# Reordering VectorE's step and spreading the block transfers over three queues in a 64-wide attention layer

## The chip, the cores and the metric

The kernel runs on one core of one Trainium2 chip. A core has five engines that run side by side, each taking its instructions in order: TensorE (PE in the profile, with its weight loads as PEld), VectorE (DVE), ScalarE (ACT), GpSimd (POOL) and SyncE (SP), which here only issues DMA transfers. They wait for one another through semaphores. The metric is the device time of one execution in microseconds (us). The kernel before took 3064.7 us, the median of three runs (3063.34 to 3066.4).

## The reference, cut to what matters

The program is a stack of four attention and feed-forward layers on four batches of 512 tokens with 256 features, in float32. The change is within the second attention layer, L1x, alone: 16 heads, each 64 wide.

```
def _L1_xattn_ref(q, k, v, ...):        # q is the layer-normed x, k and v are the context
    q = (q @ w_q + b_q)  -> [4, 16 heads, 512, 64]
    k = (k @ w_k + b_k), v = (v @ w_v + b_v)   likewise
    p = softmax(q @ k^T / 8)            # [4, 16, 512, 512]
    o = (p @ v) -> [4, 512, 1024] @ w_o + b_o
    return layernorm(o) * ln_g + ln_b   # x = x + this
```

## The kernel before, in words

`wide_attention` works in 32 groups, G: a group g is one pair of heads of one batch, 8 groups to a batch. A group has four steps t = 0 to 3, one for each tile of 128 query rows, so there are 128 steps n = 4g + t. Every engine has its own loop over n, written out by hand, and all run at once; what one engine's step n holds is fixed by the order of its code.

For one query tile (two heads at once) the chain is: scores on TensorE (L1301, 128 x 2 x 512 into one of two PSUM buffers), negated row maxima on VectorE (`maxima`, L1450), exponentials with row sums on ScalarE (`exponents`, L1394, two instructions), reciprocal of the sums on VectorE (`inverse`, L1455), scaling on ScalarE (`share`, L1402), and a transposition in 32 x 32 blocks on VectorE (`turn`, L1463). Scores run two steps ahead: step n of TensorE begins with the scores of n + 2, step n of VectorE has the maxima of n + 2 and the turn of n.

Two steps make a half group k = 0 to 63. Its turned blocks have to be brought to other partitions: of 16 block pairs (i, kb), GpSimd copies the four with i = kb (L1380), and SyncE issues the other twelve as transfers of 64 KB (L1362). They may start when the half group is turned and when the values' product of group g - 2 has freed the target (`wait_turned`). The turn of half group k waits until the transfers of k - 2 have landed (`wait_moved`), since it writes over their source.

Two groups later TensorE takes the product with the values (`weigh`, L1316: three of four parts in its step t = 0, the last in t = 1), VectorE copies it out of PSUM (`keep`, L1467), and TensorE adds the product with the output weights to four output tiles in PSUM over the eight groups of a batch (`put_out`, L1288, in its steps t = 2 and 3). The first `put_out` of a new batch clears two tiles at a time (L1286) and waits until VectorE has read the old ones (`out_tile`, L1473, L1476, L1477). Later `ask_spread` and `renew` (L1480, L1486, L1488, L120) apply the layer norm.

The projections share one PSUM bank, `aux`: values of a later batch at TensorE's t = 1 (L1276, read by VectorE's `values`, L1440), keys of group g + 2 at t = 2 (L1268, read by `take_key`, L1446), and the queries of group g + 2 at t = 3 (L1268, read by ScalarE). Each waits for the reader of the one before it. Values are projected in the groups 2 to 25, keys in the groups 4 to 29 (the first six come from an earlier stage), queries up to group 29.

Of the kernel before, what the change touches and what calls it, by code (L numbers as in the profile page):

```python
# [25 lines left out]
B, S, D = 4, 512, 256  # L26
N = B * S
NT = N // P
TB = S // P
# [1138 lines left out]
def wide_attention(c, names, early):  # L1168
# [8 lines left out]
    tag = "L1x_"  # L1177
    dk, HD, HP = 64, 1024, 8
    G = B * HP
    U = G * TB  # L1180
# [3 lines left out]
    with ExitStack() as ctx:  # L1184
# [30 lines left out]
        out = c.ps(ctx, tag + "out_acc", [P, TB, D], F32)  # L1215
# [8 lines left out]
        moved = [[c.sem(f"{tag}p_moved{i}{half}") for half in range(2)] for i in range(2)]  # L1224
        zero_set = c.sem(tag + "zero_set")
        MOVES = QB * (QB - 1)

        def value_at(g):

            return HP + g - 2 if g >= 2 and HP + g - 2 < B * HP else None  # L1230

        def key_at(g):

            return g + 2 if NK <= g + 2 < G else None
# [7 lines left out]
        def wait_moved(eng, k):  # L1242

            g, half = divmod(k, 2)
            eng.wait_ge(moved[g % 2][half], 16 * MOVES * (g // 2 + 1))
            eng.wait_ge(stayed, QB * (k + 1))

        def block_rows(i, k, kb):

            return blocks[QB * 8 * i:QB * 8 * (i + 1), k % 2, TB * kb:TB * (kb + 1), :]  # L1250

        def turned_rows(i, k, kb):

            g, half = divmod(k, 2)
            return pT[QB * 8 * kb:QB * 8 * (kb + 1), g % 2, half, i, :, :]

        def wait_turned(eng, k):
            g = k // 2
            eng.wait_ge(turned, 2 * k + 2)
            wait_pos(eng, w_done, g - 1)  # L1260

        with nc.Block() as block:
# [92 lines left out]
            @block.sync  # L1355
            def _(sp):
                for k in range(2 * G):
                    wait_turned(sp, k)
                    for i in range(QB):
                        for kb in range(QB):  # L1360
                            if i != kb:
                                sp.dma_start(turned_rows(i, k, kb), block_rows(i, k, kb)  # L1362
                                             ).then_inc(moved[k // 2 % 2][k % 2], 16)

            @block.gpsimd
            def _(pool):
                nc.gpsimd.memset(zero[:], 0.0).then_inc(zero_set, 1)
                pool.wait_ge(later_loaded, 64)
                for b in range(B):
                    at = c.x[:, b * TB:(b + 1) * TB, :]  # L1370
                    nc.gpsimd.tensor_tensor(at, at, lnb[:].unsqueeze(1).to_broadcast([P, TB, D]), ALU.add
                                            ).then_inc(x_ready, 1)
                for k in range(2 * G):
                    wait_turned(pool, k)
                    for i in range(QB):
                        if k == 0 and i == 0:
                            pool.wait_ge(x_ready, B)
                        else:
                            pool.wait_ge(stayed, QB * k + i)
                        nc.gpsimd.tensor_copy(turned_rows(i, k, i), block_rows(i, k, i)).then_inc(stayed, 1)  # L1380

            @block.scalar
            def _(act):
                def query(g, bank):
                    act.wait_ge(q_done, g + 1)
                    nc.scalar.activation(qT[:, g % 2, :], bank[:], ACT.Identity, bias=bqs[:, g % HP:g % HP + 1],
                                         scale=0.125).then_inc(q_ready, 1)

                def exponents(n):
                    act.wait_ge(m_done, n + 1)  # L1390

                    wait_pos(act, turned, n - 2)
                    for h in range(2):
                        nc.scalar.activation(p[:, n % 3, h, :], s[:, n % 2, h, :], ACT.Exp,  # L1394
                                             bias=nmax[:, n % 4, h:h + 1], accum_out=den[:, n % 4, h:h + 1]
                                             ).then_inc(e_done, 1)

                def share(n):
                    act.wait_ge(rd_done, n + 1)
                    act.wait_ge(e_done, 2 * n + 2)  # L1400
                    for h in range(2):
                        last = nc.scalar.activation(p[:, n % 3, h, :], p[:, n % 3, h, :], ACT.Copy,  # L1402
                                                    scale=rden[:, n % 4, h:h + 1])
                    last.then_inc(sc_done, 1)

                def inverse_spread(b):
                    act.wait_ge(ln_asked, b + 1)
                    nc.scalar.activation(lnv[:], vare[:], ACT.Ln).then_inc(ln_done, 1)
                    act.wait_ge(ln_done, b + 1)
                    nc.scalar.activation(rstd[:], lnv[:], ACT.Exp, scale=-0.5).then_inc(rstd_done, 1)  # L1410

                nc.scalar.preload_act_table_set("natural_log_exp_and_others")
                query(0, aux)
                query(1, op)
                exponents(0)
                exponents(1)
                share(0)
                for n in range(U):
                    g, t = divmod(n, TB)
                    if n + 2 < U:  # L1420
                        exponents(n + 2)
                    if t == 3 and g + 2 < G:
                        query(g + 2, aux)
                    if n + 1 < U:
                        share(n + 1)
                    if g >= HP and g % HP == 6 and t == 0:
                        inverse_spread(g // HP - 1)
                inverse_spread(B - 1)

            @block.vector  # L1430
            def _(dve):
# [11 lines left out]
                def take_key(g):  # L1443
                    dve.wait_ge(k_done, g - NK + 1)
                    to, bank = blocks_first(kT[:, g % NK, :], aux[:])
                    nc.vector.tensor_scalar(to, bank, bqk[:, 1, g % HP:g % HP + 1], None, ALU.add).then_inc(k_ready, 1)  # L1446

                def maxima(n):
                    dve.wait_ge(s_done, n + 1)
                    nc.vector.tensor_reduce(nmax[:, n % 4, :], s[:, n % 2, :, :], AX.X, ALU.max, negate=True  # L1450
                                            ).then_inc(m_done, 1)

                def inverse(n):
                    dve.wait_ge(e_done, 2 * n + 2)
                    nc.vector.reciprocal(rden[:, n % 4, :], den[:, n % 4, :]).then_inc(rd_done, 1)  # L1455
# [9 lines left out]
                def keep(g):  # L1465
                    dve.wait_ge(w_done, g + 1)
                    nc.vector.tensor_copy(oT[:, g % 2, :].rearrange("p (s t i b) -> p s i t b", s=2, t=2, i=QB),  # L1467
                                          op[:].rearrange("p (s i t b) -> p s i t b", s=2, t=2, i=QB)).then_inc(oT_copied, 1)

                def out_tile(j, bank):  # L1470
                    t = j % TB
                    dve.wait_ge(out_done, j // 2 + 1)
                    ins = nc.vector.tensor_tensor(ob[:, t, :], bank, bo[:], ALU.add)  # L1473
                    ins.then_inc(out_read, 1)
                    dve.wait_ge(out_read, j + 1)
                    link(nc.vector.bn_stats(st6[:, t, :], ob[:, t, :]))  # L1476
                    link(nc.vector.bn_aggr(mv[:, t, :], st6[:, t, :]))  # L1477
# [17 lines left out]
                dve.wait_ge(later_loaded, 64)  # L1495
                for n in range(U + 2 * TB):
                    g, t = divmod(n, TB)
                    if n + 1 < U:
                        inverse(n + 1)
                    if t == 2 and value_at(g) is not None:  # L1500
                        values(value_at(g), aux)
                    if n + 2 < U:
                        maxima(n + 2)
                    if n < U:
                        turn(n)
                    if t == 2 and key_at(g) is not None:
                        take_key(g + 2)
                    if t == 1 and g >= 2:
                        keep(g - 2)
                    b, r = divmod(n - 2 * TB, HP * TB)  # L1510
                    if b >= 1 and r < TB:
                        out_tile((b - 1) * TB + r, out[:, r, :])
                    b, r = divmod(g, HP)
                    if b >= 1 and r == 6 and t == 0:
                        ask_spread(b - 1)
                    if 1 <= b < B and (r, t) in ((6, 2), (6, 3), (7, 0), (7, 1)):
                        renew((b - 1) * TB + ((6, 2), (6, 3), (7, 0), (7, 1)).index((r, t)))
# [2005 lines left out]
```

## Time and profile before

| what | value |
|---|---|
| median of three runs | 3064.7 us |
| profiled execution: time, span | 3059.11 us, 3057.3 us |
| the loop of this layer in the span | 667 to 1212 us |
| TensorE busy over the span | 2619.8 us (86%) |
| VectorE, ScalarE, GpSimd busy | 63%, 57%, 33% |
| block transfers L1362 | 768, 64.0 KB each, 2.0 us from issue to landing |

The shares over the span mix eight stages. The stage in question is read from views cut to 667 to 1212 us. Busy time of TensorE comes from modelled ends of pipelined matmuls, so the distances between starts are the safer numbers. An idle time in brackets at the end of a timeline row is the idle time before that instruction, with what ended it.

### The profile page before, as it was taken

What the parts mean: (1) busy time and instruction counts of PE and PEld (TensorE: products, weight loads), DVE (VectorE), ACT (ScalarE), POOL (GpSimd) and SP (SyncE); (2) the same over time, 40 slices, a digit from 0 to 9 for tenths busy, and PEclk for the clock granted to TensorE, in tenths of its full rate; (3) what the DMA queues carried; (4) which work ended last, traced back from release to release, by engine and by line L of the source; (5) the groups of instructions that cost most, each with busy time, mean ns of one, the idle gap of its engine ahead of it and who ended that gap; (6) DMA issues with size and microseconds to landing.
All of it is one profiled execution on the core that took longest, in us unless ns stands there. A gap on an engine that the chain in (4) does not pass through costs nothing. (4 is left out here: it accounts for less than half of the span.)

```text
span 3057.3 us, 42417 instructions
## 1 busy us (share of the span) xinstructions
PE 2619.8 (86%) x13706; PEld 1425.3 (47%) x13804; DVE 1934.4 (63%) x4645; ACT 1739.1 (57%) x2858; POOL 1013.1 (33%) x1215
## 2 busy tenths in 40 slices
PE   7899979959999985677799899999868888888887
PEld 4233348933333332234233458998624444444552
DVE  6777661157777875224688630111789999999963
ACT  3566521137666773111477533332269999999953
POOL 4100020033222331111200040000568888888840
PEclk9899989979999997887799999999969999999998
DMA  5211145624444443993222266997420000100011
GB/s 172 59 49 55 45 179 206 244 79 102 102 95 95 101 95 99 419 422 140 81 61 60 66 246 236 347 344 267 139 73 22 16 24 22 29 22 18 18 31 45
DMA packets 198699, 376.17 MB, mean 123 GB/s; under 512 B 41680, under 2 KB 140752, under 8 KB 175312
## 3 DMA queue, kind: packets, MB, share of 16 engines
q1 hardware_dynamic: 183248, 348.28, 35.0%
q0 software_dynamic: 4608, 12.59, 1.3%
q10 hardware_dynamic: 10624, 12.58, 1.2%
q8 instruction: 112, 1.84, 0.2%
q14 instruction: 107, 0.88, 0.1%
HBM read 273.71 MB, written 49.15 MB: 106 GB/s over the span
## 5 line engine op out<-in xcount | busy, mean ns | idle before, releaser
L3261 DVE TENSOR_TENSOR_SCAN L3x_behind<-L3x_first_exp,L3x_beside_scan 128x513 f32<-128x513 f32 x256 | 309.4, 1209 | 0.0
L3141 POOL TENSOR_TENSOR L3x_fade<-L3x_behind,L3x_apart 128x1024 f32<-128x1024 f32 x128 | 280.5, 2191 | 71.0 <-DVE L3x_behind L3261 47.5
L1380 POOL COPY L1x_probs_T<-L1x_probs_blocks 32x512 f32<-32x512 f32 x256 | 157.3, 614 | 352.7 <-DVE L1x_probs_blocks L1463 340.8
L1394 ACT ACTIVATE L1x_probs<-L1x_scores,L1x_neg_max 128x512 f32<-128x512 f32 x256 | 173.7, 683 | 133.8 <-DVE L1x_neg_max L1450 133.3
L3179 ACT ACTIVATE L3x_first_exp<-L3x_scores,L3x_nm 128x512 f32<-128x512 f32 x256 | 226.1, 883 | 9.8 <-DVE L3x_nm L3253 9.7
L3207 ACT ACTIVATE L3x_probs_T<-L3x_probs_tp 128x512 f32<-128x512 f32 x256 | 202.3, 791 | 13.0 <-PE L3x_probs_tp L3069 12.8
L813 DVE CUSTOM_DVE_ANT_0 L0x_masked_scores<-L0x_s,L0x_mask_q 128x512 f32<-128x512 f32 x256 | 167.0, 685 | 60.7 <-issue 54.0
L1727 ACT ACTIVATE L2f_hiddenT<-L2f_hidden_ps,L2f_b1s 128x128 f32<-128x128 f32 x312 | 97.8, 364 | 184.2 <-PE L2f_hidden_ps L1662 184.0
L3187 ACT ACTIVATE L3x_fade<-L3x_fade,L3x_rl 128x512 f32<-128x512 f32 x256 | 197.8, 934 | 0.0
L1450 DVE TENSOR_REDUCE L1x_neg_max<-L1x_scores 128x2 f32<-128x1024 f32 x128 | 155.8, 1218 | 64.3 <-PE L1x_scores L1301 64.3
L808 DVE TENSOR_REDUCE L2x_neg_max<-L2x_s 128x1 f32<-128x512 f32 x256 | 164.7, 686 | 43.2 <-PE L2x_s L704 43.0
L3253 DVE TENSOR_REDUCE L3x_nm<-L3x_scores 128x1 f32<-128x512 f32 x256 | 172.9, 675 | 18.4 <-remote 17.0
L890 ACT ACTIVATE L0x_probs_T<-L0x_s 128x1024 f32<-128x1024 f32 x128 | 131.0, 1024 | 93.7 <-PE L0x_s L729 84.8
L1463 DVE STREAM_TRANSPOSE L1x_probs_blocks<-L1x_probs 128x1024 f32<-128x1024 f32 x128 | 158.2, 1236 | 37.3 <-DMA L1x_probs_T<-L1x_probs_blocks 18.8
L3132 POOL TENSOR_SCALAR L3x_fade<-L3x_fade 128x1024 f32<-128x1024 f32 x64 | 177.9, 2780 | 5.5 <-ACT L3x_fade L3199 0.2
L3279 DVE CUSTOM_DVE_ANT_0 L3x_fade<-L3x_fade,L3x_scores_again 128x512 f32<-128x512 f32 x256 | 173.7, 679 | 6.3 <-issue 6.3
L3045 PE MATMUL L3x_scores<-L3x_k_stack,L3x_q_stack 96*128 96x512 bf16 x256 | 104.3, 408 | 80.8 <-ACT L3x_first_exp L3179 77.7
L3066 PE MATMUL L3x_probs_tp<-identity,L3x_fade 128*128 128x128 f32 x1024 | 159.7, 279 | 12.1 <-POOL L3x_neg_max_parts L3150 9.1
L1402 ACT ACTIVATE L1x_probs<-L1x_probs,L1x_recip_den 128x512 f32<-128x512 f32 x256 | 169.7, 714 | 0.7 <-DVE L1x_recip_den L1455 0.7
L3066 PEld LDWEIGHTS L3x_probs_tp<-identity,L3x_fade 128*128 128x128 f32 x1024 | 128.5, 144 | 73.4 <-POOL L3x_neg_max_parts L3150 26.9
L890 ACT ACTIVATE L2x_probs_T<-L2x_s 128x1024 f32<-128x1024 f32 x128 | 130.9, 1024 | 46.7 <-PE L2x_s L726 45.2
L1301 PE MATMUL L1x_scores<-L1x_k_T,L1x_q_T 64*128 64x512 f32 x512 | 148.8, 660 | 9.9 <-ACT L1x_probs L1394 9.9
(547 smaller groups left out, 5994.7 us busy)
## 6 DMA issues: line engine op xcount, KB each, us to landing
L1x_probs_T<-L1x_probs_blocks SPq DMA_DIRECT2D x768, 64.0 KB, 2.0
L2f_w1s<-in_L_w SPq DMA_DIRECT2D x39, 1024.0 KB, 7.8
L2f_w2s<-in_L_w SPq DMA_DIRECT2D x39, 1024.0 KB, 6.2
L1f_w1s<-in_L_w SPq DMA_DIRECT2D x32, 1024.0 KB, 18.4
L1f_w2s<-in_L_w SPq DMA_DIRECT2D x32, 1024.0 KB, 12.2
L0f_w1s<-in_L_w SPq DMA_DIRECT2D x16, 1024.0 KB, 6.2
L0f_w2s<-in_L_w SPq DMA_DIRECT2D x16, 1024.0 KB, 5.2
L0x_q_stack<-L0x_q_parts SPq DMA_DIRECT2D x96, 64.0 KB, 2.6
```

What stands on the lines that cost most here:

```text
L890: nc.scalar.activation(pT[:, i, 2 * j:2 * j + 2, :], s2[:, j, :, :], ACT.Exp).then_inc(p_done, 1)
L1394: nc.scalar.activation(p[:, n % 3, h, :], s[:, n % 2, h, :], ACT.Exp, bias=nmax[:, n % 4, h:h + 1], accum_out=den[:, n % 4, h:h + 1]).then ...
L1402: last = nc.scalar.activation(p[:, n % 3, h, :], p[:, n % 3, h, :], ACT.Copy, scale=rden[:, n % 4, h:h + 1])
L3066: nc.tensor.matmul(tp[:, t % 2, kt, :], fz[:, f, kt * P:(kt + 1) * P], c.ident[:], start=(kt == 0), stop=False, is_transpose=True)
L3132: nc.gpsimd.tensor_scalar(fz[:, f:f + 2, 0:S], fz[:, f:f + 2, 0:S], 1e-5, None, ALU.max).then_inc(clip2_done, 1)
L3141: nc.gpsimd.tensor_tensor(fz[:, f:f + 2, :], bs[:, fb:fb + 2, 0:S], w, ALU.mult).then_inc(y_done, 1)
L3179: nc.scalar.activation(ex[:, t, 1:S + 1], sA[:, t % 2, :], ACT.Exp, bias=nm1[:, f:f + 1]).then_inc(e_done, 1)
L3187: nc.scalar.activation(fz[:, f, 0:S], fz[:, f, 0:S], ACT.Ln, scale=rl[:, f:f + 1]).then_inc(ln_done, 1)
L3207: nc.scalar.activation(pT[:, i % 4, :, t * P:(t + 1) * P], tp[:, t % 2, :, :], ACT.Exp).then_inc(p_done, 1)
L3253: nc.vector.tensor_reduce(nm1[:, f:f + 1], sA[:, t % 2, :], AX.X, ALU.max, negate=True).then_inc(m_done, 1)
L3261: nc.vector.tensor_tensor_scan(bs[:, f, :], ex[:, t, :], beside[:, 0:1].to_broadcast([P, S + 1]), 0.0, ALU.add, ALU.bypass).then_inc(f_don ...
L3279: nc.vector.tensor_tensor_reduce(fz[:, f, 0:S], fz[:, f, 0:S], sB[:, t % 2, :], 1.0, -3e38, ALU.mult, ALU.max, mx2[:, f:f + 1]).then_inc(s ...
```

## The change

VectorE's step n changes its order. Before: `inverse(n+1)`, `values` (t = 2), `maxima(n+2)`, `turn(n)`, `take_key` (t = 2), `keep` (t = 1), an output tile. After: `maxima(n+2)`, `inverse(n+1)`, `keep` (t = 1), `values` (t = 2), `take_key` (t = 3), `turn(n)`, output tiles. The four output tiles of a finished batch were read in the four steps of group 8b + 2; now two are read in the last step of group 8b + 1, one in each of the two steps behind. GpSimd issues two of the twelve transfers of every half group, (0, 1) and (1, 0), ahead of its copies. Of the last half group ScalarE issues six.

```
+        pool_moved = [c.software_sem(f"{tag}p_pool_moved{half}") for half in range(2)]
+        by_pool = ((0, 1), (1, 0))
+        by_act = ((0, 2), (0, 3), (1, 2), (1, 3), (2, 0), (2, 1))
...
-            eng.wait_ge(moved[g % 2][half], 16 * MOVES * (g // 2 + 1))
+            eng.wait_ge(moved[g % 2][half], 16 * (MOVES - len(by_pool)) * (g // 2 + 1))
+            eng.wait_ge(pool_moved[half], 16 * len(by_pool) * (g + 1))
...
-                            if i != kb:
+                            last_by_act = k == 2 * G - 1 and (i, kb) in by_act
+                            if i != kb and (i, kb) not in by_pool and not last_by_act:
                                 sp.dma_start(turned_rows(i, k, kb), block_rows(i, k, kb)
...
                     wait_turned(pool, k)
+                    for i, kb in by_pool:
+                        pool.dma_start(turned_rows(i, k, kb), block_rows(i, k, kb)).then_inc(pool_moved[k % 2], 16)
...
+                wait_turned(act, 2 * G - 1)
+                for i, kb in by_act:
+                    act.dma_start(turned_rows(i, 2 * G - 1, kb), block_rows(i, 2 * G - 1, kb)
+                                  ).then_inc(moved[(G - 1) % 2][1], 16)
...
                     g, t = divmod(n, TB)
+                    if n + 2 < U:
+                        maxima(n + 2)
                     if n + 1 < U:
                         inverse(n + 1)
+                    if t == 1 and g >= 2:
+                        keep(g - 2)
                     if t == 2 and value_at(g) is not None:
                         values(value_at(g), aux)
-                    if n + 2 < U:
-                        maxima(n + 2)
+                    if t == 3 and key_at(g) is not None:
+                        take_key(g + 2)
                     if n < U:
                         turn(n)
-                    if t == 2 and key_at(g) is not None:
-                        take_key(g + 2)
-                    if t == 1 and g >= 2:
-                        keep(g - 2)
-                    b, r = divmod(n - 2 * TB, HP * TB)
-                    if b >= 1 and r < TB:
-                        out_tile((b - 1) * TB + r, out[:, r, :])
+                    b, r = divmod(n - 2 * TB + 1, HP * TB)
+                    if 1 <= b < B and r < 3:
+                        for t_out in ((0, 1), (2,), (3,))[r]:
+                            out_tile((b - 1) * TB + t_out, out[:, t_out, :])
```

## Rows read from the trace of the kernel before

**Rows 1.** Windows: us, busy of PE, PEld, DVE, ACT, POOL, then PEclk, DMA share, GB/s.

```profile
667.00:729.13 62.13, 50.58 (x148) 17.14 (x147) 43.02 (x55) 46.60 (x105) 23.27 (x31) 0.84 0.35 82
729.13:1086.86 357.73, 345.21 (x1147) 127.22 (x1148) 278.43 (x381) 250.32 (x558) 108.31 (x177) 0.99 0.42 99
866.00:912.10 46.10, 46.10 (x156) 16.97 (x154) 37.27 (x52) 32.93 (x74) 14.87 (x24) 1.00 0.43 101
1086.86:1151.55 64.69, 56.20 (x194) 21.18 (x195) 48.11 (x68) 44.76 (x100) 19.28 (x32) 0.97 0.40 94
1127.60:1172.00 44.40, 37.81 (x138) 13.55 (x136) 34.50 (x48) 32.29 (x75) 14.87 (x24) 1.00 0.44 102
1151.55:1212.40 60.85, 33.61 (x121) 13.42 (x120) 34.97 (x64) 20.56 (x48) 12.61 (x20) 0.83 0.30 71
```

**Rows 2.** Timeline, 900 to 917 us: start, length, engine, line, what.

```profile
900.66 1.13 PE L1301 MATMUL L1x_scores<-L1x_k_T,L1x_q_T 64*128 64x512 f32 x4
900.73 0.14 DVE L1455 RECIPROCAL L1x_recip_den<-L1x_den 128x2 f32<-128x2 f32 x1
900.79 0.67 DVE L1440 TENSOR_TENSOR L1x_v_even<-L1x_aux,L1x_bv 128x512 f32<-128x512 f32 x1
...
901.84 1.22 DVE L1450 TENSOR_REDUCE L1x_neg_max<-L1x_scores 128x2 f32<-128x1024 f32 x1 [0.38 <-PE L1x_scores L1301]
...
902.68 1.88 PE L1268 MATMUL L1x_aux<-context_T,L1x_wk 128*128 128x512 f32 x4
902.98 1.23 DVE L1463 STREAM_TRANSPOSE L1x_probs_blocks<-L1x_probs 128x1024 f32<-128x1024 f32 x1
...
904.50 1.13 PE L1301 MATMUL L1x_scores<-L1x_k_T,L1x_q_T 64*128 64x512 f32 x4
904.60 0.75 DVE L1446 TENSOR_SCALAR L1x_k_T<-L1x_aux,L1x_bqk 128x512 f32<-128x512 f32 x1 [0.40 <-PE L1x_aux L1268]
...
908.33 1.13 PE L1301 MATMUL L1x_scores<-L1x_k_T,L1x_q_T 64*128 64x512 f32 x4
...
916.10 1.13 PE L1301 MATMUL L1x_scores<-L1x_k_T,L1x_q_T 64*128 64x512 f32 x4
```

**Rows 3.** Timeline of PE, 916 to 922 us.

```profile
919.54 1.98 PE L1268 MATMUL L1x_aux<-context_T,L1x_wk 128*128 128x512 f32 x4 [1.12 <-DVE L1x_v_even L1440]
921.46 1.13 PE L1301 MATMUL L1x_scores<-L1x_k_T,L1x_q_T 64*128 64x512 f32 x4
```

**Rows 4.** Timeline of SP: the whole layer, and 771.6 to 786.7 us.

```profile
678.19 514.36 SPq L1362 DMA_DIRECT2D L1x_probs_T<-L1x_probs_blocks  x768
...
771.63 15.10 SPq L1362 DMA_DIRECT2D L1x_probs_T<-L1x_probs_blocks  x24
```

**Rows 5.** Timeline, 826 to 852 us: a new batch's first output products.

```profile
841.97 0.39 PE L1286 MATMUL L1x_out_acc<-L1x_zero,identity_bf 128*128 128x512 bf16 x1 [3.66 <-DVE L1x_out_biased L1473]
...
843.11 3.53 PE L1268 MATMUL L1x_aux<-L1x_x_normed_T,L1x_wq 128*128 128x512 f32 x4
```

**Rows 6.** Waits in 668 to 1215 us: who waited for whom, us in total, times, longest.

```profile
PE L1x_out_acc L1286 <- DVE L1x_out_biased L1473: 10.9, 3, 3.7
```

**Rows 7.** Timeline, 1172 to 1202 us: the end of the layer.

```profile
1178.08 2.37 DVE L1463 STREAM_TRANSPOSE L1x_probs_blocks<-L1x_probs 128x1024 f32<-128x1024 f32 x2 [0.42 <-issue]
...
1194.14 5.55 PE L1316 MATMUL L1x_o_acc<-L1x_probs_T,L1x_x_normed 128*64 128x512 f32 x16 [7.37 <-issue]
```

**Rows 8.** Timeline of PE, 1112 to 1133 us.

```profile
1129.76 1.13 PE L1288 MATMUL L1x_out_acc<-L1x_wo,L1x_o_T 128*128 128x256 f32 x4 [0.99 <-DVE L1x_o_T L1467]
```

**Rows 9.** Issues elsewhere: one GpSimd line, one ScalarE transfer.

```profile
L1874 POOL DMA_INDIRECT L0f_disp<-L0f_x_normed,L0f_slot_put x16: 959/963/1222, 437.9 to 457.1; - x16
...
12.34 0.43 ACTq L101 DMA_DIRECT2D x_resident<-in_x  x1
```

**Rows 10.** Timeline of DVE, 1164 to 1166 us.

```profile
1164.07 0.44 DVE L1486 SCALAR_TENSOR_TENSOR L1x_out_biased<-L1x_out_biased,L1x_out_mv,L1x_ln_g 128x256 f32<-128x256 f32 x1
...
1165.41 0.15 DVE L1455 RECIPROCAL L1x_recip_den<-L1x_den 128x2 f32<-128x2 f32 x1
```

## The prediction

> **What bounds the kernel now.** I read the windows of this layer first. In three groups of heads out of one batch TensorE is busy for 46.10 of 46.10 us at the full clock, while VectorE has 37.27 and ScalarE 32.93 [rows 1]. The timeline then shows what that means: the scores start at 900.66, 904.50, 908.33 and, one group after the first, at 916.10 [rows 2]. A group takes 15.44 us, and TensorE's starts follow one another without a hole. So in the middle of the layer TensorE is the bound, and whatever delays it there is added to the end.
>
> The second limit is close behind. SyncE issues 24 transfers in 15.10 us without a pause, 0.63 us each, so a half group of twelve takes 7.55 us, and two of them 15.1 us, beside TensorE's 15.44 [rows 4]. Over the layer an issue takes 514.36 / 768 = 0.67 us, holes included. SyncE decides where TensorE has less to do: while the queue fills at the start, and in the last groups.
>
> TensorE does stall at three kinds of places. At three batch edges it waits for VectorE to read the old output tiles, 10.9 us in all [rows 6]. At the end it waits 7.37 us for the last transfers [rows 7]. And now and then VectorE copies the values late; then TensorE idles for 1.12 us in front of its key projection [rows 3]. This last kind is rare now.
>
> **The change part by part.** I go by the stretches of the windows view [rows 1], with the profiled execution of 3059.11 us as the base.
>
> *Maxima first, values behind them.* In its step t = 2 TensorE issues the scores, the output product and the key projection; the last may not start before `values` has emptied the aux bank. Before, VectorE runs `values` at 900.79, ahead of the maxima, and TensorE's key projection starts at 902.68, 2.02 us after the scores, with no wait [rows 2]. After, VectorE must take the maxima of these same scores first. They start 901.84 - 900.66 = 1.18 us behind the scores, the next VectorE instruction starts 902.98 - 901.84 = 1.14 later, the one behind the reciprocal 900.79 - 900.73 = 0.06 later, and `values` takes 0.67 [rows 2]. That is 3.05 us. The projection starts some 0.06 later, and the next scores 921.46 - 919.54 = 1.92 behind it [rows 3]: 5.03 us in place of 904.50 - 900.66 = 3.84. The stall is 1.19 us, about the size that happened once by itself [rows 3]. It comes in each group that has both projections, 4 to 25: 22 x 1.19 = 26.2 us.
>
> *Keys one step later.* `take_key` ran at 904.60, as soon as the projection ended, and the query projection behind it never waited. Now it stands in the step t = 3, behind the maxima of the scores that TensorE issues just ahead of the query projection. The same sum, with 0.75 for `take_key`: 1.18 + 1.14 + 0.06 + 0.75 + 0.06 + 1.92 = 5.11 in place of 908.33 - 904.50 = 3.83 [rows 2, 3]: 1.28 us in the groups 4 to 29, 26 x 1.28 = 33.3 us. Nothing on TensorE can slip in ahead of the waiting projection, as its order is fixed; queued behind it are the next scores, and for these wait the maxima, the exponentials and the next turn. ScalarE and VectorE have the room (71% and 81% busy in the full stretch) but no way to give it back.
>
> *Output tiles sooner.* The first two tiles are read three steps ahead of the clearing matmul that needs them, the last one two steps ahead, so all three waits of the edges go [rows 6]. The wait of 3.66 us also left the clock low: the query projection behind it took 3.53 us where 1.88 is usual [rows 2, 5]. An edge is thus worth 3.66 + 1.65 = 5.3 us and something for the VectorE delays around it. I don't add this; I price the stretches by full groups.
>
> *Stretch 729 to 1087 us (groups 4 to 25).* It takes 357.73 us for 22 x 15.44 = 339.7 us of packed work; the 18.0 us between are two edges and SyncE's lateness. After: 22 x (15.44 + 1.19 + 1.28) = 394.0, and some 1 us for the clearing matmuls: 395.0. That is **+37.3 us**.
>
> *Stretch 1087 to 1152 us (groups 26 to 29).* Without the 1.92 us of values a group packs into 13.52 us. It takes 64.69 for four, with an edge and with SyncE's 15.1 per group. `keep` now runs ahead of `turn`, which ends the 0.99 us wait of the output product each group has [rows 8]. After: 4 x (13.52 + 1.28) + 0.5 = 59.7: **-5.0 us**.
>
> *Transfers from GpSimd.* SyncE's ten take 6.3 us per half group, 12.6 per group. GpSimd is free for this: 14.87 of 46.10 us [rows 1]. A transfer from GpSimd isn't in this layer's trace; the nearest row has 0.96 us for an issue [rows 9]. Bounds: 0.4 us, as a ScalarE issue [rows 9], and 2.0, twice the row. I take 0.96, hidden at either end: two issues and four copies of 0.62 (14.87 us in 24 pieces, rows 1) fill 3.3 to 6.5 of the 8.9 us that a half group will take. Where TensorE is the bound this gives nothing. From 678 to 729 us SyncE sends seven half groups; each shortens by 1.27 us, 8.9 at most, nothing at least (TensorE's own work, at a clock of 0.84, fills much of it). I take **-7 us**, since the turns there wait for transfers nearly every second step.
>
> *The end, from 1151.55.* Here VectorE replaces SyncE as the limit: a step of it has some 2.6 us (1.14 and 0.06 and a turn of 1.23, with small waits), and in four steps 1165.41 - 1164.07 = 1.34 more for `renew` [rows 2, 10]. Put one behind the other from the scores at 1151.55 on, with ScalarE's steps between, the last turn ends some 26.4 us later, now 28.9: 2.4 us sooner. Now the last turn ends at 1180.45 and the values' product starts at 1194.14, 13.7 us later, as SyncE still has two half groups to send [rows 7]. After, SyncE has no backlog and four to send, ScalarE six, GpSimd two: 6 x 0.63 = 3.8, and 2.0 to land, rounded up to 6.3 us. That saves 7.4: **-9.8 us** in all, between 5 and 11.
>
> **Sum:** 37.3 - 5.0 - 7.0 - 9.8 = +15.5 us, 3074.6 for the profiled execution. That one lies 5.6 us under the median, so the median forecast is 3064.7 + 15.5 = **3080 us**. Errors: 0.2 us in a stall is 10 us over 48 of them, the start 0 to -9, the end 5 to 11. The likeliest case's own range is 3068 to 3094.
>
> Does it help at all to issue from more queues? The DMA engines are at a share of 0.43 in the full stretch [rows 1], while SyncE issues without a hole [rows 4]: the queue's issue time is what is scarce. The Trainium skill (DMA: Bandwidth & Descriptors, Issuing engines are not separate DMA queues) says that issuing from several engines saves only the sequencer's time and that this is usually small beside the transfer. By it the -7 and most of the -9.8 would be gone. The trace speaks against that here.
>
> **Rivals.**
> *Faster.* The two waits cost nothing, because TensorE's apparent fullness hides slack and the late copies fit in it. Then the middle stretch goes to 340.7 (-17), the next to 54.6 (-10), with -7 and -9.8: 3064.7 - 43.9 = 3021. If half of the stalls stays, 3021 + 28 = 3049. Against it stand the measured 1.12 us idle and the 5.36 us between scores at the one late copy [rows 3]. It decides if the added waits come to under 0.9 us each on average (44 us over 48). Chance 0.15.
> *Clock.* The stalls lower TensorE's clock as the 3.66 us hole did, which cost 1.65 us more [rows 5]. Twice per group would be 48 x 1.65 = 79, once 26 x 1.65 = 43: 3123. Against it: behind the 1.12 us hole the projection ran at 1.92, and in 1127 to 1172 TensorE is busy for 37.81 of 44.40 us, about what I expect, at a clock of 1.00 [rows 1, 3]. Chance 0.08.
> *Transfers no faster.* The six of ScalarE and the two of GpSimd land as late as SyncE's did, because GpSimd issues late or the engines share: the start and the end gain nothing, 3080 + 15 = 3095. Chance 0.08.
> *A wash.* Stalls smaller than summed and gains at their upper ends, within 6 us of before. Chance 0.09.
> The forecast has 0.60.
>
> **How the numbers follow.** 0.2% is 6 us, about what a measurement here can tell from none. Faster: 0.15 and a little of the wash's edge, 0.16; same 0.10; slower 0.74. The range leaves out the faster rival and the clock's: 3055 to 3104.
>
> **What would show it.** In the changed profile's waits, TensorE before L1268 should wait some 26 times for the key copy and 22 times for the values copy, near 1 us each, where both are a few us in all now; scores in a full group should lie near 3.8, 4.0, 5.0 and 5.1 us apart, the group at 17.9; the waits of L1286 for the output tiles should be gone; SyncE should show holes of over 2 us between half groups; the hole ahead of the last values' product should be short. The forecast is wrong if a full group stays below 16.5 us, or if the clock in the middle stretch falls under 0.95.

## The result and the profile after

The changed kernel takes 3074.93 us (median of six runs, 3068.89 to 3077.44) against 3063.34 us before (median of six runs, the three of above and three more, 3059.31 to 3066.4). The ratio is 1.0035, with a 95% interval of 1.0024 to 1.0047: it is slower by 7 to 14 us. The medians are 11.6 us apart. The profiled execution has a span of 3072.0 us, 14.7 more than before; that difference is the larger one because the profiled execution of the kernel before, at 3059.11 us, was faster than any of these six. Forecast were 3080 us, 15.5 more than before.

The windows view of the changed kernel, cut at the same scores as in [rows 1] (columns: us, busy of PE, PEld, DVE, ACT, POOL, then PEclk, DMA share, GB/s):

```profile
667.00:724.33 57.33, 50.07 (x150) 16.84 (x148) 43.11 (x55) 46.78 (x107) 30.64 (x45) 0.85 0.40 94
724.33:1118.71 394.38, 351.95 (x1149) 122.72 (x1148) 274.34 (x384) 251.03 (x558) 150.47 (x266) 1.00 0.39 89
1118.71:1178.37 59.66, 55.48 (x196) 20.07 (x195) 46.66 (x66) 45.31 (x100) 27.26 (x49) 1.00 0.46 105
1178.37:1228.00 49.63, 32.05 (x121) 13.02 (x120) 34.11 (x62) 19.95 (x45) 16.67 (x29) 0.87 0.34 81
```

The groups 4 to 25 grew from 357.73 to 394.38 us, and each of the other three stretches shrank. TensorE is busy for 352 of the 394 us, where it was for 345 of 358. VectorE and ScalarE work as long as before. So of the 36.7 us that were added 29.9 are idle time of TensorE in this view (12.5 before, 42.4 now), and the other 6.7 are longer busy times by modelled ends. The waits view says for whom TensorE is idle (who waited for whom, line, us in total, times, longest; values have two names, as the batches alternate between two tiles):

```profile
PE L1x_aux L1272 <- DVE L1x_k_T L1457: 25.6, 26, 1.2
PE L1x_aux L1272 <- DVE L1x_x_normed L1451: 13.3, 14, 1.2
PE L1x_aux L1272 <- DVE L1x_v_even L1451: 7.7, 8, 1.2
```

The key projection waits 14 + 8 = 22 times for the values copy, the query projection 26 times for the key copy: 46.6 us, 0.97 us each. The output tiles no longer stand in the list of TensorE's waits, where they had 10.9 us [rows 6]. The timeline of TensorE shows one of the waits for the key copy and what it does to the distance of the scores:

```profile
916.13 1.13 PE L1305 MATMUL L1x_scores<-L1x_k_T,L1x_q_T 64*128 64x512 f32 x4
917.19 1.13 PE L1292 MATMUL L1x_out_acc<-L1x_wo,L1x_o_T 128*128 128x256 f32 x4
919.31 1.98 PE L1272 MATMUL L1x_aux<-L1x_x_normed_T,L1x_wq 128*128 128x512 f32 x4 [0.99 <-DVE L1x_k_T L1457]
921.22 1.13 PE L1305 MATMUL L1x_scores<-L1x_k_T,L1x_q_T 64*128 64x512 f32 x4
...
925.01 1.13 PE L1305 MATMUL L1x_scores<-L1x_k_T,L1x_q_T 64*128 64x512 f32 x4
...
928.99 1.13 PE L1305 MATMUL L1x_scores<-L1x_k_T,L1x_q_T 64*128 64x512 f32 x4
```

The step with the wait takes 5.09 us where it took 3.83 [rows 2]; the steps t = 0 and 1 take 3.79 and 3.98 as before. The idle time shown is 0.99 us, the loss 1.26: the projection takes 1.98 us where one without a wait takes 1.88, and in a packed step it starts 0.17 us before the modelled end of the output product (1.06 + 1.13 after the scores against 2.02 in [rows 2]). 0.99 + 0.10 + 0.17 is 1.26. Step t = 2, with the values, takes 5.03 us in most groups. A group is 17.88 us against 15.44.

SyncE has time now; in the groups 4 to 25 it pauses 43 times for over 1 us between two half groups, 37 times for over 2 us:

```profile
911.36 18.39 SPq L1367 DMA_DIRECT2D L1x_probs_T<-L1x_probs_blocks  x21
```

That is 0.88 us per transfer, holes included, where 24 in a row took 0.63 each [rows 4]. At the end of the layer (timeline of all engines, 1180 to 1232 us) the last values' product starts 7.1 us after the last turn has ended (1204.96), where it was 13.7 [rows 7]:

```profile
1203.71 1.25 DVE L1474 STREAM_TRANSPOSE L1x_probs_blocks<-L1x_probs 128x1024 f32<-128x1024 f32 x1 [0.26 <-ACT L1x_probs L1409]
1204.99 3.81 ACTq L1437 DMA_DIRECT2D L1x_probs_T<-L1x_probs_blocks  x6
1205.25 0.98 POOL L1381 DMA_DIRECT2D L1x_probs_T<-L1x_probs_blocks  x2 [0.43 <-DVE L1x_probs_blocks L1474]
...
1212.08 3.65 PE L1320 MATMUL L1x_o_acc<-L1x_probs_T,L1x_x_normed 128*64 128x512 f32 x16 [1.24 <-issue]
```

### The profile page after: what moved, and what is told of

It is laid out like the page before. It is cut to its first block and busy times, and to the rows that moved or that the text cites. A ratio compares the mean times of both kernels' runs of the same rounds, so it can differ in the third digit from the quotient of the medians.

```text
span 3072.0 us, 42607 instructions
## 1 busy us (share of the span) xinstructions
PE 2626.5 (85%) x13804; PEld 1415.7 (46%) x13804; DVE 1923.6 (63%) x4645; ACT 1739.9 (57%) x2858; POOL 1072.6 (35%) x1343
## 5 line engine op out<-in xcount | busy, mean ns | idle before, releaser
L1381 POOL DMA_DIRECT2D L1x_probs_T<-L1x_probs_blocks x128 | 63.1, 497 | 302.3 <-DVE L1x_probs_blocks L1474 302.3
L1474 DVE STREAM_TRANSPOSE L1x_probs_blocks<-L1x_probs 128x1024 f32<-128x1024 f32 x128 | 157.7, 1232 | 4.7 <-issue 2.3
L890 ACT ACTIVATE L2x_probs_T<-L2x_s 128x1024 f32<-128x1024 f32 x128 | 130.9, 1024 | 48.0 <-PE L2x_s L726 46.6
```

The source lines that it names most:

```text
L890: nc.scalar.activation(pT[:, i, 2 * j:2 * j + 2, :], s2[:, j, :, :], ACT.Exp).then_inc(p_done, 1)
```

## The experiments

The theory: the change is two changes. Spread queues, an earlier `keep` and earlier output tiles give back some 40 us; the copies out of the shared bank, now behind the maxima, cost nearly 60. The rival: the copies could be early or late without much difference, and something else (the queues, VectorE's load) sets the time. A second rival is TensorE's clock.

Beside the times I give the length of the layer in the profiled execution, from the first scores to the end of the last instruction that renews x (L1488, after the change L1499): 544.4 us before, 560.0 after. The lengths of stretches are distances between starts of scores in the timeline. Of the edits only the lines that matter are shown, and an `if` with its call stands in one line.

**Both copies back.** Values ahead of the maxima, keys behind the turn of t = 2. The edit moves `inverse` back ahead of the maxima too; the rest is as changed.

```
+                    if n + 1 < U:  inverse(n + 1)
+                    if t == 2 and value_at(g) is not None:  values(value_at(g), aux)
                     if n + 2 < U:  maxima(n + 2)
-                    if n + 1 < U:  inverse(n + 1)
                     if t == 1 and g >= 2:  keep(g - 2)
-                    if t == 2 and value_at(g) is not None:  values(value_at(g), aux)
-                    if t == 3 and key_at(g) is not None:  take_key(g + 2)
                     if n < U:  turn(n)
+                    if t == 2 and key_at(g) is not None:  take_key(g + 2)
```

> The change with the two copies out of the shared bank back where they were: values ahead of the maxima, keys at the end of step t = 2; the queues and the early output tiles stay. The theory of the two waits: all 48 waits of TensorE for these copies go (21.0 and 25.6 us of idle time in the changed kernel, some 0.1 us more each in the projection that starts cold), a full group falls from 17.88 to 15.44 us, and the time to 3075 - 57 = 3018 us, some 45 us under the kernel before. The rival, that the waits stand for slack that something else would use up (transfers or VectorE as the next limit), has under half of it back: over 3046 us, with a full group of 16.5 us or more.

3018.88 us (3017.98 to 3019.7), ratio to the kernel before 0.9866 (0.9849 to 0.9882). The layer takes 503.9 us, 56.1 less than in the changed kernel. The windows of this run:

```profile
725.31:1068.74 343.43, 340.95 (x1147) 126.04 (x1149) 278.75 (x382) 250.68 (x557) 149.99 (x264) 1.00 0.45 102
1068.74:1123.78 55.04, 54.49 (x194) 20.23 (x194) 47.13 (x68) 44.58 (x100) 27.26 (x48) 1.00 0.48 112
```

TensorE is busy for 340.95 of 343.43 us and then for 54.49 of 55.04. Of the 48 waits two are left, of 1.0 and 0.9 us for the values copy, in the groups 15 and 23 where VectorE also has the layer norm. Nothing else has taken up the time: the rival falls. Run again later it gave 3018.55 us, ratio 0.9861 (0.9845 to 0.9877).

> Both copies back, a second time, on the chip of these runs, as the base for the two runs that differ from it by a few us: 3019 us.

**One copy back at a time.**

```
+                    if t == 2 and value_at(g) is not None:  values(value_at(g), aux)
                     if n + 2 < U:  maxima(n + 2)
                     ...
-                    if t == 2 and value_at(g) is not None:  values(value_at(g), aux)
```

> The change with only the values copy back ahead of the maxima; keys stay in t = 3 behind them. If the two waits add up one by one: 22 x 1.19 = 26 us less than the change, 3049 us, and the waits of the key projection for the values copy gone while the 26 waits of the query projection for the key copy stay. If one stall only hides the other (the second takes up what the first gives back), the time stays within 8 us of 3075.

3049.82 us, ratio 0.9964 (0.9952 to 0.9976). The group is 16.70 us, of which 1.26 more than the packed 15.44. The waits view has this row:

```profile
PE L1x_aux L1272 <- DVE L1x_k_T L1457: 26.2, 26, 1.3
```

The values' waits went and the keys' stayed as they were. The other one:

```
-                    if t == 3 and key_at(g) is not None:  take_key(g + 2)
                     if n < U:  turn(n)
+                    if t == 2 and key_at(g) is not None:  take_key(g + 2)
```

> The change with only the key copy back behind the turn of t = 2; values stay behind the maxima. Key projection now ends 1.2 us later than in the kernel before, so the key copy is still read ahead of the query projection: 26 x 1.28 = 33 us less than the change, 3042 us. The rival: with the late values the key copy is late too, behind the next step's work, and less than 20 us comes back, over 3055 us.

3047.93 us, ratio 0.9956 (0.9941 to 0.9971). The group is 16.63 us, 1.19 above the packed one, as summed. The layer is 28.3 us shorter than the changed one (531.7 us), where 33 were expected. Most of the missing 5 us lies in the groups 15 and 23: there the key projection waits 2.1 us for the values in place of 1.2, and the groups take 17.80 and 19.42 us. VectorE has the layer norm of the batch before in these groups, and in the first of them its timeline has no idle time between the key copy at 906.95 and the values copy at 922.00. TensorE's timeline has the two waits:

```profile
922.72 1.98 PE L1272 MATMUL L1x_aux<-context_T,L1x_wk 128*128 128x512 f32 x4 [2.09 <-DVE L1x_v_even L1451]
...
1057.57 3.62 PE L1272 MATMUL L1x_aux<-context_T,L1x_wk 128*128 128x512 f32 x4 [2.08 <-DVE L1x_x_normed L1451]
```

Behind the second the granted clock was at its lower level of 1.2 GHz, and the projection took 3.62 us; behind the first, of the same size, it was not.

Together: 26.4 us for the values and 28.3 for the keys, 54.7 of the 56.1 us that both give. The waits add up, within 2 us.

**Step or place.** Both copies ahead of the maxima, the key copy still one step later than before.

```
+                    if t == 2 and value_at(g) is not None:  values(value_at(g), aux)
+                    if t == 3 and key_at(g) is not None:  take_key(g + 2)
                     if n + 2 < U:  maxima(n + 2)
                     ...
-                    if t == 2 and value_at(g) is not None:  values(value_at(g), aux)
-                    if t == 3 and key_at(g) is not None:  take_key(g + 2)
```

> The change with both copies ahead of the maxima in their steps: values first in t = 2, the key copy first in t = 3 (one step later than in the kernel before, but ahead of the maxima). It tells the place beside the maxima from the step: if only the place behind the maxima costs, there is no wait for either copy and the time is that of both copies back, about 3018 us, within 4 us. If taking the key a step later costs by itself, it is over 3030.

3022.29 us, ratio 0.9864 (0.9847 to 0.988), layer 505.3 us: the same as with both copies back (503.9, again 504.7), within the error. The step t = 3 costs nothing, and neither does the place of `inverse`, which stays behind the maxima here. What costs is the place behind the maxima, since these wait for scores that TensorE issues in the same step.

**The wait made longer.** The values copy one place later still, behind the turn.

```
-                    if t == 2 and value_at(g) is not None:  values(value_at(g), aux)
                     if t == 3 and key_at(g) is not None:  take_key(g + 2)
                     if n < U:  turn(n)
+                    if t == 2 and value_at(g) is not None:  values(value_at(g), aux)
```

> The change with the values copy one place later still, behind the turn of its step. If TensorE's wait simply is the time until VectorE reaches the copy, each of the 22 waits grows by one turn, 1.16 us: 3075 + 25 = 3100 us, full group 19.04 us. If there is slack in the loop, or the turn runs in the shade of something, under 3085.

3130.63 us, ratio 1.0226 (1.0209 to 1.0243): 56 us slower than the change, where 22 turns of 1.16 us make 25. TensorE's timeline and, below it, the window of the groups 4 to 25 show why:

```profile
923.99 3.33 PE L1272 MATMUL L1x_aux<-context_T,L1x_wk 128*128 128x512 f32 x4 [2.05 <-DVE L1x_v_even L1451]
```

```profile
727.47:1177.87 450.40, 382.74 (x1148) 130.28 (x1149) 273.68 (x384) 250.84 (x556) 150.44 (x266) 0.93 0.34 78
```

The hole grew from 0.95 to 2.05 us, as expected. But the projection behind it took 3.33 us in place of 1.98: the granted clock fell to its lower level of 1.2 GHz in 19 of the 22 groups, at the end of such a hole or behind it, and its mean over these groups is 0.93. Most groups take 20.7 us; the three without the lower clock take 19.0, the number expected. So the clock rival is a real mechanism. In the changed kernel it didn't act: there the clock is 1.00 over the groups 4 to 29, with 48 holes of about 1 us in them. The length of one hole doesn't settle it alone, as the two equal holes with only the key copy back show; what else decides is open.

**Order alone.** The kernel before with VectorE's new order only; its one queue and its late tiles stay.

```
+                    if n + 2 < U:  maxima(n + 2)
                     if n + 1 < U:  inverse(n + 1)
+                    if t == 1 and g >= 2:  keep(g - 2)
                     if t == 2 and value_at(g) is not None:  values(value_at(g), aux)
-                    if n + 2 < U:  maxima(n + 2)
+                    if t == 3 and key_at(g) is not None:  take_key(g + 2)
                     if n < U:  turn(n)
-                    if t == 2 and key_at(g) is not None:  take_key(g + 2)
-                    if t == 1 and g >= 2:  keep(g - 2)
```

> The kernel before with only VectorE's order (maxima first, keep sooner, values and keys behind); one queue of transfers, output tiles as before. The 48 waits come in full, 58 us; SyncE's 15.2 us per group no longer matter beside 17.9, which gives back about 5, and the start and the edges stay: 3063 + 50 = 3113 us. If the queues and tiles were needed for the stalls, or if the old kernel's limits hide them, under 3090.

3112.04 us, ratio 1.0163 (1.0146 to 1.018), layer 594.7 us, 50.3 more than before. The full group is 17.89 us, as in the changed kernel. The stalls need nothing of the rest of the change.

**Queues alone.** The kernel before with only the transfers spread over three engines.

```
+        pool_moved = [c.software_sem(f"{tag}p_pool_moved{half}") for half in range(2)]
+        by_pool = ((0, 1), (1, 0))
+        by_act = ((0, 2), (0, 3), (1, 2), (1, 3), (2, 0), (2, 1))
...
+                    for i, kb in by_pool:
+                        pool.dma_start(turned_rows(i, k, kb), block_rows(i, k, kb)).then_inc(pool_moved[k % 2], 16)
...
```

> The kernel before with only the transfers spread (GpSimd two of twelve, ScalarE six of the last half group); VectorE's order and the tiles as before. By the ledger: 5 us at the start, some 5 us of SyncE's lateness in the full groups, 8 to 10 at the end and a few in the groups 26 to 29, with the three edges left: 3063 - 19 = 3044 us. By the rule that issuing from other engines saves little: 3060 or more.

3041.88 us, ratio 0.9931 (0.9914 to 0.9948), layer 524.1 us, 20.4 less. It comes from the start (61.6 to 55.8 us), the full groups (357.7 to 354.3) and the end (60.4 to 49.7). The edges stay (the row of the waits view), and so does a wait that the groups 27 to 29 have for `keep`, the one of [rows 8] (the row of TensorE's timeline):

```profile
PE L1x_out_acc L1290 <- DVE L1x_out_biased L1484: 10.8, 3, 3.6
```

```profile
1109.44 1.13 PE L1292 MATMUL L1x_out_acc<-L1x_wo,L1x_o_T 128*128 128x256 f32 x4 [0.99 <-DVE L1x_o_T L1478]
```

With `keep` ahead of the turn (both copies back) these groups take 13.5 us, here 14.6.

**Tiles alone.** The kernel before with only the output tiles read sooner.

```
-                    b, r = divmod(n - 2 * TB, HP * TB)
-                    if b >= 1 and r < TB:  out_tile((b - 1) * TB + r, out[:, r, :])
+                    b, r = divmod(n - 2 * TB + 1, HP * TB)
+                    if 1 <= b < B and r < 3:
+                        for t_out in ((0, 1), (2,), (3,))[r]:  out_tile((b - 1) * TB + t_out, out[:, t_out, :])
```

> The kernel before with only the output tiles read sooner. Three holes of 3.66 us and their low clock go. If TensorE alone paced the layer, 3 x 5.3 to 6.8 us would come back: 3063 - 18 = 3045. My theory says that SyncE, which needs 7.6 us a half group and a pause of 4 to 5 us at each edge to catch up, then becomes the bound: 768 issues of 0.635 us and some 14 us of slow issues from 678 us on end at about 1180, 12 us sooner than now at most, so 3051 to 3055, with hardly a hole between half groups of transfers.

3045.21 us (3042.33 to 3051.3), ratio 0.9957 (0.9941 to 0.9972): 9 to 18 us less; in the profiled layer 14.7 less. That lies between the two expectations, the 18 us of TensorE alone and the 8 to 12 of SyncE's limit. The three edge groups gave 5.4, 5.0 and 5.1 us, and the groups 4 to 29 together 16.0; 1.3 of it were lost again at the end of the layer. There SyncE's limit shows:

```profile
678.05 498.68 SPq L1362 DMA_DIRECT2D L1x_probs_T<-L1x_probs_blocks  x768
```

768 transfers in 498.68 us are 0.649 each, against 514.36 before [rows 4], and no two of them start more than 1.9 us apart. SyncE issues without a rest, and the last two groups still wait for it (61.7 us from the scores of step 122 on, where the spread queues have 49.7). I had put the floor of the queue 3 us too high: the last issue ends at 1176.7, not at 1180. Tiles alone (-14.7) and queues alone (-20.4) sum to 35.1 us; in the run with both copies back, which has the earlier `keep` too, it is 40.5. `keep` was not run alone, so what of the other 5 us is its own, and what comes of tiles and queues together, is not shown; the 1 us in each of the groups 27 to 29 is the part that can be seen.

**ScalarE's share of the end.** Both copies back, but the last half group without ScalarE.

```
-        by_act = ((0, 2), (0, 3), (1, 2), (1, 3), (2, 0), (2, 1))
+        by_act = ()
```

> Both copies back, GpSimd's two transfers kept, but the last half group's other ten all from SyncE, none from ScalarE. The six issues of 0.63 us come behind SyncE's four: last landing 2.5 us later than ScalarE's were (3.81 us of issues in parallel), so 3019 + 3 = 3022 us. If the end's gain were ScalarE's doing as a whole, +8 or more, 3027.

3027.32 us, ratio 0.9887 (0.987 to 0.9903): 8.8 us over both copies back, as the rival said, with an error of some 5 us. In the profiled layer, from the scores of step 122 on, it is 5.5 us (55.1 against 49.6). The row of TensorE's timeline for the last values' product here, and the same product in the run with both copies back:

```profile
1164.14 4.99 PE L1320 MATMUL L1x_o_acc<-L1x_probs_T,L1x_x_normed 128*64 128x512 f32 x16 [5.39 <-issue]
```

```profile
1157.42 3.65 PE L1320 MATMUL L1x_o_acc<-L1x_probs_T,L1x_x_normed 128*64 128x512 f32 x16 [0.93 <-issue]
```

My 2.5 us had left out two things: the six issues stand in one queue behind the ten of the half group before and four of their own, so that the last one ends 4.0 us later than with both copies back; and with the hole of 5.39 us the clock falls, so that the product itself takes 4.99 us in place of 3.65. The other 3 us of the median lie outside the layer or within the error; that is open.

**A version that beats both.** Both copies back, and the layer norm of a finished batch spread over four groups.

```
-                    if b >= 1 and r == 6 and t == 0:  ask_spread(b - 1)
-                    if 1 <= b < B and (r, t) in ((6, 2), (6, 3), (7, 0), (7, 1)):  renew(...)
+                    if 1 <= b < B and r == 2 and t == 2:  ask_spread(b - 1)
+                    if 1 <= b < B and t == 0 and 3 <= r <= 6:  renew((b - 1) * TB + r - 3)
 ScalarE:
-                    if g >= HP and g % HP == 6 and t == 0:  inverse_spread(g // HP - 1)
+                    if g >= HP and g % HP == 2 and t == 3:  inverse_spread(g // HP - 1)
```

> Both copies back (as in the run of 3018.9 us), and the layer norm's work on a finished batch moved: asked for in group 8b + 2, and one renew of 1.34 us in the step t = 0 of the groups 8b + 3 to 8b + 6 in place of four in a row at 8b + 6 and 8b + 7. With the late values of group 8b + 7 gone (two such groups take 16.7 in place of 15.4 us) and the last two groups free of four renews where VectorE is the bound, 2.5 + 4 us come back: 3012 us. If the last groups are bound by ScalarE or the transfers instead, 3016.

3015.48 us (3011.52 to 3020.71), ratio 0.9853 (0.9834 to 0.9872). It beats the kernel before by 1.5%; against both copies back the intervals overlap, and the expected 3012 us were missed. In the profiled layer it is 502.0 us against 504.7 and 503.9. The 2.4 us of the full groups came (341.0 against 343.4 us). At the end only 1.6 came of 4, and the groups 27 and 29 lost as much (14.08 and 14.61 us in place of 13.53 and 13.55): there the output product waits 0.48 and 1.02 us for `keep`, with another 1.34 us of `renew` on VectorE in the step before.

## Why the prediction was right, and where not

The direction and the main mechanism came out. The size is +15.5 us forecast, +15.6 in the profiled layer, but +11.6 between the medians, with an interval of 7 to 14: the forecast added its difference to a median while it was worked out on the profiled execution of 3059.11 us, which is faster than all six of the kernel before. That the layer agrees to 0.1 us is luck too, as the terms missed by up to 1.7 us and the errors cancel (+36.7, -5.0, -5.3, -10.8). By its own steps:

- *The stalls.* 1.19 us for the values and 1.28 for the keys were summed from rows of the kernel before; 1.19 (5.03 - 3.84) and 1.26 (5.09 - 3.83) came, in the groups named, apart from four of the values' waits that cost up to 0.3 us more. The runs with one copy back showed that they add up, the one with the key copy ahead of the maxima that the place and not the step costs.
- *Groups 4 to 25.* +37.3 forecast, 357.7 to 394.4 measured, +36.7.
- *Groups 26 to 29.* -5.0 forecast, 64.7 to 59.7 measured. `keep` ahead of the turn is in it, as said.
- *The start.* The term was mis-sized: -7 forecast, 61.6 to 56.3 measured, -5.3. Group 3 gave 3.6 of it (17.35 to 13.72 us) and group 2 1.1, while the groups 0 and 1 hardly changed (25.0 to 24.5 us). The premise held: VectorE idles for 1.4 to 2.4 us ahead of a turn at 687, 695, 702, 710 and 726 us in the kernel before. But TensorE's own work sets a floor: from 712.00 to 724.33 us in the changed kernel it is busy for 12.33 of 12.33 us, at a clock of 1.00.
- *The edges.* 5.3 us each by the hole and the slow projection behind it; 5.4, 5.0 and 5.1 came with the tiles alone.
- *The end.* -9.8 forecast, 60.4 to 49.7 measured, -10.8, near the bound of 11, but by other terms. The last turn ends 26.6 us after the scores (26.4 forecast; the 2.4 for it should read 2.5), and the product starts 7.1 us later and not 6.3, as SyncE still had some four issues of the half group before to send: "no backlog" was wrong. That makes 8.9 us. The other 1.9 is the product itself, 3.65 us in place of 5.55 [rows 7], at a mean clock of 1.00 in place of 0.65, as the hole ahead of it is short now; the sum had nothing for it. ScalarE's six issues carry 5.5 us of the end, as the run without them showed.
- *GpSimd's issue.* Taken at 0.96 us from an indirect transfer; it took 0.49 (0.98 for two, the row above). It was hidden, so nothing came of the error.
- *The clock.* Given a chance of 0.08 as a lasting effect, and absent. The margin was not known: the 48 holes of 1 us left the clock alone, with 22 holes of 2.05 us it fell in 19 groups.
- *Queues.* With the transfers alone spread the layer is 20.4 us shorter. SyncE had issued nearly without a pause for 514 us while the DMA engines were at a share of 0.42. The rival of transfers that land no faster falls with it. The Trainium skill (DMA: Bandwidth & Descriptors, Issuing engines are not separate DMA queues) calls the sequencer's time that issuing from several engines saves usually small beside the transfer. Here an issue takes 0.63 us beside 2.0 to landing, and twelve in a row were the limit; the runs decide.

The faster rival (3021 us) gave nearly the time of the version with both copies back (3018.9). Its sum was right for a kernel without stalls. Its premise, that the waits are hidden, was wrong.

## What to carry to other kernels

When two engines share one buffer in a fixed order, look for the place of each copy relative to instructions that wait for the other engine in the same step: a copy put behind one of these can't run until the very engine that waits for it has moved on, and on a packed engine all of that is lost. Price a reordering per period from starts in the timeline, and multiply; the two stalls were right here to a few per cent. A change of several parts is worth taking apart: the place of two copies lost 56 us here, and the rest together gained 40.

## What was not expected of the hardware

The granted clock stayed at 1.00 through 48 holes of about 0.97 us in front of TensorE's projections, and fell to the lower level in 19 of 22 groups with a hole of 2.05 us; this doubled the price of the longer wait, 56 us for 25 us of waiting. Of two single holes of 2.09 and 2.08 us, with only the key copy back, one brought the lower level and one did not. An issue of a plain 64 KB transfer from GpSimd took 0.49 us (0.98 for two); from start to start an issue takes 0.63 on SyncE (15.10 / 24 [rows 4]) and 0.64 on ScalarE (3.81 / 6).
